# Key-bias sums of the second sequence moved to its value stage, first products reordered, and four token tiles turned by a transposing load

## What was changed

There are four parts.

1. Token tiles 28 to 31 of the first sequence (group 1) are no longer turned on TensorE. They are normalized into `xn2` and `acc`, stored in `xn0_d`, and group 1 comes through a transposing load at its key step. Waits that stood for the last turn now stand for this store.
2. The first key product waits for 13 of the 16 pieces of `mt`, and its last two steps for the rest.
3. At the start of attention, and of the feed-forward part, product 1 stands ahead of product 5. `dve_y` of the last tile moves from step 4 to step 6 of the feed-forward part.
4. In the second sequence the sums in `accb` for groups 0 to 6 in order run among the value evictions, and the cut into three bf16 parts after them; the last group sums in the key stage, without a cut, and is added up in f32.

```diff
+        if s == 0 and g == 1:
+            e.wait_ge(x0_st, 16 * 4)
+            e.dma_start_transpose(out=xq[1][:].rearrange("d (c k) -> d c k", c=8),
+                                  in_=xn0_d[:, :]).then_inc(xq_ld[1], 16)
+        elif s == 0:
...
-                e.wait_ge(mt_ev, 16)
+                e.wait_ge(mt_ev, 13)
...
+                if s == 0 and k == 0 and c >= 6:
+                    e.wait_ge(mt_ev, 2 * c + 2)
...
-        if s > 0:
+        if s > 0 and o < 7:
             e.wait_ge(bt_cut, 4 * o + 4)
...
-            if s == 0:
+            if s == 0 or o == 7:
                 ins = e.matmul(out=pst[:, 32 + t:33 + t], lhsT=accb[o % 2][:, j * 128:(j + 1) * 128], rhs=one_f[:],
...
-            for i in range(NT):
-                if i == 31:
-                    pe_vec_w(e)
-                pe_turn(e, i)
-                if 2 <= i < 30:
+            for i in range(30):
+                if i < 28:
+                    pe_turn(e, i)
+                if i >= 2:
                     pe_values(e, 0, (i - 2) // 4, (i - 2) % 4)
+            pe_vec_w(e)
             pe_vecs(e)
             pe_fold(e)
...
             if b == 0:
+                pe_s1(e, n0)
                 pe_s5(e, n0)
-                pe_s1(e, n0)
...
-        pe_g5(e, 0, 0)
         for g in range(NCG):
             for r in range(NH):
                 pe_g1(e, g, r)
+                if g + r == 0:
+                    pe_g5(e, 0, 0)
...
+    def dve_bt(e, s, o, c):
+
+        k = 8 * (s * 8 + o) + c
+        bt = accb[o % 2]
+        src = xk_of(s, o)[:, c * 512:(c + 1) * 512]
+        if c == 0:
+            e.tensor_scalar(out=bt[:], in0=src, scalar1=uvec[:, 0:1], scalar2=None,
+                            op0=ALU.mult).then_inc(bt_add, 1)
+        else:
+            e.wait_ge(bt_add, k)
+            e.scalar_tensor_tensor(out=bt[:], in0=src, scalar=uvec[:, c:c + 1],
+                                   in1=bt[:], op0=ALU.mult, op1=ALU.add).then_inc(bt_add, 1)
...
         for c in range(8):
             k = 8 * m + c
...
-            if c == 7 and s > 0:
-                dve_bt_cut(e, o)
+            if s == 0 or o == 7:
+                dve_bt(e, s, o, c)
...
+                        if o == 0 and j == 2:
+                            dve_bt_start(e, o)
+                            for c in range(2):
+                                dve_bt(e, s, o, c)
+                        elif o > 0:
+                            if j == 0:
+                                dve_bt_start(e, o)
+                            for c in range(2 * j, 2 * j + 2):
+                                dve_bt(e, s, o, c)
+                    if o == 0:
+                        for c in range(2, 8):
+                            dve_bt(e, s, o, c)
+                    dve_bt_cut(e, o)
                 dve_keys(e, s, o)
...
+    def pool_store_x0(e, i):
+        e.wait_ge(x_normed, i + 1)
+        e.dma_start(out=xn0_d[(i - 28) * 128:(i - 27) * 128, :], in_=x_normed_at(i)).then_inc(x0_st, 16)
```

More of the change, by code:

```diff
@@ L70, in build_nc @@
     xt_d = nc.dram_tensor("xt_d", [NG, 128, 4096], BF16, kind="Internal").ap()
+    xn0_d = nc.dram_tensor("xn0_d", [512, D], BF16, kind="Internal").ap()
     xn_d = nc.dram_tensor("xn_d", [S, D], BF16, kind="Internal").ap()
@@ L260, in build_nc @@
     x1_st = sem("x1_st")
+    x0_st = sem("x0_st")
     xh_ld = sem("xh_ld")
@@ L314, in place_of, with x_normed_at @@
         g, j = XORD[i // 4], i % 4
-        a = xqh if i >= 28 else xq[g % 2][:, :]
-        return a.rearrange("d (c k) -> d c k", c=8)[:, :, j * 128:(j + 1) * 128]
+        return xq[g % 2][:, :].rearrange("d (c k) -> d c k", c=8)[:, :, j * 128:(j + 1) * 128]
+    def x_normed_at(i):
+        if i < 30:
+            return xn2[i % 2][:, :]
+        return acc[:, :].bitcast(BF16)[:, (i - 30) * 1024:(i - 29) * 1024]
     def kc_stored(e, s, g):
@@ L405, in sync_xk @@
                 e.wait_ge(xt_st[0], 16 * 4)
-                e.wait_ge(xt_st[1], 16 * 4)
+                e.wait_ge(xt_st[1], 16 * 3)
             else:
@@ L1088, in act_norm_x @@
         if i < NT:
-            if i >= 2:
+            if 2 <= i < 30:
                 e.wait_ge(x_turned, i - 1)
-            e.activation(out=xn2[i % 2][:], in_=xr[i % NXR][:], func=AF.Identity, scale=q.r,
+            e.activation(out=x_normed_at(i), in_=xr[i % NXR][:], func=AF.Identity, scale=q.r,
                          bias=q.x).then_inc(x_normed, 1)
@@ L1096, in act_norm_x @@
             else:
-                e.wait_ge(x_turned, NT)
+                e.wait_ge(x0_st, 16 * 4)
             e.activation(out=xn2[1][:], in_=xr1[:], func=AF.Identity, scale=q.r,
@@ L1103, in act_place @@
         e.wait_ge(x_turned, i + 1)
-        if pos == 7:
-            e.wait_ge(x_normed, 28)
-        elif pos >= 2:
+        if pos >= 2:
             e.wait_ge(v_mm, 4 * (pos - 1))
@@ L1196, in act_program @@
                         act_rs_x(e, i + 1)
-                    act_place(e, i)
+                    if i < 28:
+                        act_place(e, i)
                     if i + 1 < NT:
@@ L1292, in act_ffn @@
     def act_ffn(e):
+        act_y(e, fn(0, 0), 0, 0)
         act_s5(e, fn(0, 0), 0, 0)
-        act_y(e, fn(0, 0), 0, 0)
         act_rz(e, NSEQ * NT - 1)
@@ L1384, in dve_bt_cut, with dve_bt_start @@
         e.tensor_tensor(out=bt_part(o, 2), in0=bt[:], in1=bt_part(o, 1), op=ALU.subtract).then_inc(bt_cut, 1)
+    def dve_bt(e, s, o, c):
[9 more added lines that the diff above has]
+                                   in1=bt[:], op0=ALU.mult, op1=ALU.add).then_inc(bt_add, 1)
+    def dve_bt_start(e, o):
+        e.wait_ge(xq_ld[KORD[o] % 2], 16 * xq_load(1, "k", KORD[o]))
+        if o == 0:
+            for i in range(3):
+                e.wait_ge(z_st[i], 16 * ((NT - i + 2) // 3))
+            e.wait_ge(x2_set, NT)
+        if o >= 2:
+            e.wait_ge(stat_mm, 8 + o - 1)
     def dve_keys(e, s, o):
@@ L1401, in dve_keys @@
             e.wait_ge(stat_mm, m - 1)
-        sq, bt = accs[o % 2], accb[o % 2]
+        sq = accs[o % 2]
         for c in range(8):
             k = 8 * m + c
[L1405 to L1412, removed]
-            if c == 7 and s > 0:
-                dve_bt_cut(e, o)
+            if s == 0 or o == 7:
+                dve_bt(e, s, o, c)
             e.wait_ge(k_sq, k + 1)
@@ L1839, in dve_ffn @@
                     dve_y_stat(e, zt)
-                elif g == 0 and r == 4:
+                elif g == 0 and r == 6:
                     dve_y(e, zt)
@@ L1908, in pool_store_xt @@
         e.wait_ge(x_placed, 4 * pos + 4)
-        e.dma_start(out=xt_d[g], in_=xqh if pos == 7 else xq[g % 2][:]).then_inc(xt_st[pos % 2], 16)
+        e.dma_start(out=xt_d[g], in_=xq[g % 2][:]).then_inc(xt_st[pos % 2], 16)
+    def pool_store_x0(e, i):
+        e.wait_ge(x_normed, i + 1)
+        e.dma_start(out=xn0_d[(i - 28) * 128:(i - 27) * 128, :], in_=x_normed_at(i)).then_inc(x0_st, 16)
     def pool_wprep(e, b, j):
@@ L1940, in gpsimd_program @@
                     c += 1
-            pool_store_xt(e, pos)
+            if pos < 7:
+                pool_store_xt(e, pos)
+        for i in range(28, NT):
+            pool_store_x0(e, i)
         e.wait_ge(wv1_ld, 16)
```

## What the kernel has to compute

```python
x = L0_attn_t                                   # (16, 4096, 1024) f32
q, k, v = split(layernorm(x) @ W_qkv.T + b_qkv) # 1024 columns each
a = softmax(q @ k.T / 32) @ v
x = x + layernorm(a)
h = silu(layernorm(x) @ wg.T) * (layernorm(x) @ wu.T)   # int weights / 127, 3072 hidden
x = x + layernorm(h @ wd.T)
```

## The kernel as it stood

| | before |
|---|---|
| time, median of 3 runs | 4020.57 us (3994.11 to 4428.22) |
| the profiled execution's own time | 3993.56 us |
| its span on the slowest core | 3992.0 us |
| TensorE busy (matmul) | 3917.6 us, 98% |
| VectorE busy | 2226.0 us, 56% |
| ScalarE busy | 1389.5 us, 35% |
| GpSimd busy | 242.7 us, 6% |
| share of TensorE in the chain that ended last | 93% |
| granted TensorE clock, mean | 0.998 |

### Profiler output for the unedited kernel

How to read it: one execution, slowest core, us unless ns; L and a number is a source line. 1 busy time by engine, 2 the same in 40 slices (tenths; PEclk the granted TensorE clock), 3 DMA queues, 4 the chain that set the end, 5 groups by cost and what they waited for, 6 DMA issues and landing times.

```text
span 3992.0 us, 60895 instructions; the slowest of 8 cores (3987.4 to 3992.0 us)
## 1 busy us (share of the span) xinstructions
PE 3917.6 (98%) x18730; PEld 1783.3 (45%) x18730; DVE 2226.0 (56%) x3532; ACT 1389.5 (35%) x2507; POOL 242.7 (6%) x353
## 2 busy tenths in 40 slices
PE   7999999999999999999999999999999999999998
PEld 3444444444444444444444444444444444444443
DVE  5475555555556655655555446464645455464645
ACT  5565252424323350505051332323232323323231
POOL 1000000000010001010101040000000000000000
PEclk9999999999999999999999999999999999999999
DMA  9555454545555757585768754455353545454451
GB/s 234 180 192 169 151 171 154 168 156 159 157 163 112 166 145 198 150 203 153 182 180 165 215 150 157 141 158 167 120 178 113 187 116 175 127 162 143 156 165 69
DMA packets 304596, 639.42 MB, mean 160 GB/s; under 512 B 143520, under 2 KB 161952, under 8 KB 300448
## 3 DMA queue, kind: packets, MB, share of 16 engines
q1 hardware_dynamic: 256112, 476.12, 41.9%
q0 software_dynamic: 48176, 159.41, 14.1%
HBM read 472.92 MB, written 162.53 MB: 159 GB/s over the span
## 4 chain that ended last, share of the span: by engine, by line
PE 93%; DVE 3%; issue 2%; DMA 1%; ACT 1%; DVEq 0%; SPq 0%; ACTq 0%; POOL 0%; POOLq 0%
PE xw L881 22%; PE pvk L659 4%; PE pvk L632 4%; PE xw L897 4%; PE yv L913 4%; PE xw L951 4%; PE yv L932 4%; PE xw L922 4%; PE xw L941 4%; PE yv L905 4%; PE xw L803 3%; PE xw L814 3%; PE yv L794 3%; PE xw L779 3%; PE xw L752 3%; PE yv L769 3%
## 5 line engine op out<-in xcount | busy, mean ns | idle before, releaser
L881 PE MATMUL xw<-v,p 128*128 128x512 bf16 x4096 | 891.2, 379 | 0.0
L881 PEld LDWEIGHTS xw<-v,p 128*128 128x128 bf16 x4096 | 400.1, 98 | 481.4
L1479 DVE TENSOR_TENSOR xw<-xw,s 128x512 f32<-128x512 f32 x352 | 246.1, 699 | 429.8 <-PE xw L951 314.9
L1127 ACT ACTIVATE yv<-xw 128x512 f32<-128x512 f32 x352 | 204.9, 582 | 531.4 <-PE xw L897 223.0
L1473 DVE TENSOR_TENSOR yv<-xw,s 128x512 f32<-128x512 f32 x352 | 244.3, 694 | 242.8 <-PE xw L803 199.2
L1715 DVE SCALAR_TENSOR_TENSOR hact<-xw,silu 128x512 bf16<-128x512 f32 x192 | 132.7, 691 | 322.7 <-ACT silu L1283 322.6
L1496 DVE TENSOR_TENSOR acc<-acc,p 128x1024 f32<-128x1024 f32 x248 | 301.4, 1215 | 10.3 <-ACT p L1138 5.7
L1119 ACT ACTIVATE s<-yv 128x512 f32<-128x512 f32 x352 | 210.0, 597 | 199.2 <-PE yv L1009 81.5
L1277 ACT ACTIVATE silu<-yv 128x512 bf16<-128x512 f32 x192 | 114.6, 597 | 365.3 <-PE yv L905 365.2
L632 PE MATMUL pvk<-wv,xq 128*128 128x512 bf16 x1024 | 230.5, 381 | 6.2 <-DVE v L1355 6.2
L659 PE MATMUL pvk<-xq,mt 128*128 128x512 bf16 x960 | 210.7, 379 | 1.1 <-ACT mt L1211 1.1
(11 more groups left out here) (198 smaller groups left out, 5382.7 us busy)
## 6 DMA issues: line engine op xcount, KB each, us to landing
ring<-wc_d SPq DMA_DIRECT2D x192, 512.0 KB, 4.3
ring<-wc_d SPq DMA_DIRECT2D x192, 384.0 KB, 3.4
ring<-kc_d SPq DMA_DIRECT2D x128, 512.0 KB, 4.7
ring<-kc_d SPq DMA_DIRECT2D x128, 384.0 KB, 3.5
tt<-t SPq DMA_DIRECT2D x64, 512.0 KB, 5.4
z_d<-tt POOLq DMA_DIRECT2D x64, 512.0 KB, 3.8
tt<-z_d SPq DMA_DIRECT2D x64, 512.0 KB, 3.4
out<-tt POOLq DMA_DIRECT2D x64, 512.0 KB, 3.0
```

The source lines that it names most:

```text
L881: ins = e.matmul(out=xw[j % 2][:, hf * 512:(hf + 1) * 512], lhsT=p[:, ti * 1024 + j * 128:ti * 1024 + (j + 1) * 128], rhs=v[:, ti * 1024 + ...
L1479: e.tensor_tensor(out=pw[i], in0=px[i], in1=s5[i][:], op=ALU.add).then_inc(wb_set, 1)
```

## Forecast, written ahead of the run

TensorE, busy 98% of the span, was taken to bound the kernel, so only single waits and removed products count: 2.8 + 1.1 + 6 + 1.3 + 2.5 + 1.5 = 15.2 us off 3994 gives 3979; predicted 3980 us, range 3970 to 4010.

## Measured

The edit hardly moved the run time (-0.37%).

The changed kernel takes 3981.39 us, the median of 15 runs (3980.6 to 4394.92), against 3994.11 us for the kernel before, also of 15 runs (3991.84 to 4681.22). In some executions of every kernel the cores of one die showed a lower granted clock and took longer, and the ratios and all medians from here on leave such executions out. The ratio is 0.9963, with a 95% interval of 0.9946 to 0.998, so the kernel is faster, clear of the noise. The medians are 3981.0 and 3993.2 us, 12.2 us or 0.31% apart; the ratio, which goes by means, comes out at 0.37% since one execution of 4020.57 us of the kernel before stayed in.

A forecast was written before the change was run, and what follows sets the result against it.

The forecast's parts named there:

- Four tiles no longer turned on TensorE and the wait for the last normalized tile gone: First value stage: four fewer turns at 0.45 us give 1.8 us, the 0.98 us wait goes too; 2.8 us.
- Keys no longer waiting for all pieces of the matrix `mt`: Key stage: it no longer waits for all of `mt`, a gain of 1.1 us.
- Value evictions no longer late: Second sequence: bias sums leave VectorE's key stage, so following value evictions are no longer late; about 6 of 6.2 us.
- The last statistics: Ahead of the last statistics: the 1.8 us wait goes, products in f32 cost an estimated 0.5 back; 1.3 us.
- The two attention starts: Attention starts, product 1 first: 1.0 us for the first, 1.5 for the second, whose store of keys starts some 2 us earlier.
- The feed-forward start and the later `dve_y`: Start of the feed-forward part, product 1 first and `dve_y` later: estimated at 1.5 us together.
- The feared other side: Seven value stages each end 3 us late, the transposing load holds keys up by 5: 4005 us, slower; no own chance given.

## Review

### Why the prediction was right, and which steps missed

The prediction was 3980 us, from 15.2 us of waits and products taken off TensorE; the kernel took 3981.4. The main cause of the 12.2 us between the medians is that the sums of the key bias of the second sequence left VectorE's key stage: with them put back alone the kernel took 3987.0 us instead of 3981.0, which is half of the gain. In the kernel before, VectorE ended each key stage late, and six value products waited 1.0 us each for the eviction of a value tile; one more wait of 1.8 us stood ahead of the last statistics. The rest of the gain is spread over the turns on TensorE, the order of the first products and the earlier start of the keys.

That the time was so close is partly luck: one term was counted too high, since the sums brought a new wait with them, and gains that stood in no term made up for part of it.

Point by point, each with what was predicted for it:

- Four tiles no longer turned on TensorE and the wait for the last normalized tile gone, 2.8 us. The first value stage fell by 3.2 us on the mean of the cores, and with the four turns put back alone 2.6 us of it came back. About right; 0.6 us of the fall is not explained.
- Keys no longer waiting for all pieces of the matrix `mt`, 1.1 us. The stretch from the fold to the first key product fell by 1.2 us. Right in size; no run took this part back alone.
- Value evictions no longer late, 6 us. The six waits went, all 5.9 to 6.2 us of them. But the step that they would leave nothing in their place failed. The first sum of the first group waits for the store of the last attention tile, since both use one memory, and the fourth value eviction stands behind it, so a key product waited 0.3 to 3.2 us for that eviction, by core. On five of the cores another key product of the same stage then waited 1.5 us for a square on ScalarE that waits for VectorE. On the other three, cores 3, 4 and 7, the granted clock fell to half while TensorE waited, which made the stage 1.5, 2.7 and 1.5 us longer. With that group's sums alone back in the key stage all three losses were gone on every core, at the price of one wait of 1.0 us for a late eviction, and the time fell to 3978.0 us.
- The last statistics, 1.3 us: the wait of 1.8 went. The products in f32 were mis-sized: the statistics of the four token tiles take 1.2 us (from 1363.19 to 1364.40) instead of 0.4 (1371.57 to 1371.97), so they cost 0.8 us, not 0.5, and the term is 1.0. What the term left out is that the wait had been followed by a half clock on four of the eight cores of the kernel before, and that went too: 1.7 us on each, 0.8 on the mean.
- The two attention starts, 1.0 and 1.5 us. The first gave 0.9. The second waited 1.6 us on the mean before and 0.2 after, a gain of 1.4: with product 5 first again the wait was 1.0 on every core, so the earlier store of the keys gave 0.6 of it and the order 0.8.
- The feed-forward start and the later `dve_y`, 1.5 us: 1.2 us on the mean up to the first product 6 of that part, and 0.9 us of it came back with product 5 ahead of product 1 again. The step was about right, but for the `dve_y` I can show no gain of its own: a wait of 1.1 us of product 7 for VectorE some 30 us into the feed-forward part stands in both traces.

The three terms of the second sequence's projections and attention start (6, 1.3 and 1.5) made 8.8 us, and 6.6 were measured on the mean of the cores. The waits and clocks of the traces account for them (mean of the 8 cores, us):

| second sequence, projections | gained |
|---|---|
| six late evictions, 1.14 each (steps of 29.17 and 28.03 us) | 6.8 |
| wait ahead of the last statistics | 1.8 |
| half clock behind it, on four cores | 0.8 |
| wait at the attention start | 1.4 |
| statistics in f32 | -0.8 |
| new wait for the value eviction | -1.8 |
| new wait for a square, on five cores | -0.9 |
| half clock in the first key group, on three cores | -0.7 |
| sum | 6.6 |

Against 15.2 the mean of the 8 spans fell by 13.7 us: 2.2 less in these terms, and 0.7 more elsewhere, most of it (0.6) ahead of the first value product and behind the feed-forward start, where no part of the change was counted. The slowest core gained less than the mean, 12.4 us in the profiled executions, since the cores now lie further apart: the slowest one was 1.8 us above the mean before and is 3.1 above it now. That comes from the first key group, where core 4 had the longest wait and the longest stretch at half clock.

The feared other side did not come. It was a case in which each value stage ends 3 us late because evictions and sums share VectorE, and the transposing load holds up the keys by 5 us. With the sums inside, evictions still start 3.45 us apart and wait 0.7 us for TensorE; the transposing load landed 11.0 us after its issue at 246.86, and no key product waited for it. In the groups read, the moved sums brought no wait of their own; only the place of the first group's was bad.

### What to carry to other kernels

When work is moved ahead on an in-order engine, look at its first piece's waits, not only at its time: what it waits for now also holds up all that stands behind it. A wait that was harmless at the start of the key stage cost up to 3.2 us once an eviction stood behind it, and moving one group out of seven back won 3.0 us. On 8 cores judge such a wait by the slowest core: it cost one core 0.3 us and another 3.2, and a comparison on the best core would have missed it. Then add up the waits of a stretch, core by core, and hold the sum against its length: what was missing here, up to 2.7 us on a core, was a lower granted clock, which the lists of waits don't show.

### What the runs showed of the hardware that I had not expected

Three attention tiles of 512 KB stored before this stretch landed 3.5 to 3.6 us after their issue on core 4 of the changed kernel; the last one, with the new wait behind it, took 12.5 us. In the kernel before it took 12.8 us on core 4, and nothing on TensorE waited for it. Two loads of 2 MB, `mt` and `wv2`, are issued at 1143.76 and 1144.13, and the store at 1148.79. The DMA view of core 4 from 1146 to 1162 us (queue, kind: packets, MB, share of 16 engines), and its issues:

```profile
q1 hardware_dynamic: 288, 4.19, 79.4%
q0 software_dynamic: 304, 1.05, 16.1%
...
z_d<-tt POOLq DMA_DIRECT2D x1, 512.0 KB, 12.5
```

The two queues moved about as many packets, 288 and 304, but 4.19 MB against 1.05: packets of 14.5 KB on one side and 3.5 on the other, worked out from these rows. By the Trainium skill, "DMA: Bandwidth & Descriptors", section "Queues, rings and completion order", each DMA engine goes round between the queue rows that have work, a packet at a time. The counts of 288 and 304 packets agree with that. The queue of the store then got a fifth of the bytes (1.05 of 5.24 MB, other small stores included) and not half of them. That this is why the store landed late is not shown, as another order of these transfers wasn't tried.

The granted clock can fall within a single short wait, and it need not do so on every core. In the first key group TensorE waited 3.0, 3.2 and 2.5 us on cores 3, 4 and 7, and the granted clock went to 0.50, its level of 1.2 GHz; on core 0 it waited 2.5 us too and the clock stayed at 1.00. In the kernel before all eight cores waited 1.8 us ahead of the last statistics, and the clock fell on four. Behind the fall 32 products took 8.74 us instead of 7.07.
